# Attention phases of a four-layer kernel: query and key splits and value clips on VectorE, filler transposes at two waits, bias rows loaded one phase earlier

### What is the reference?

```python
# x: (4, 512, 512), 32 heads of 16
x = x + attn_a(layernorm(x))   # clip(qkv, -8, 8), layernorm of q and k, ALiBi, causal softmax, Wout
x = x + ffn(layernorm(x))      # 1376 wide, 4-bit codes, low-rank term
x = x + attn_b(layernorm(x))   # q, k, v with biases bq, bk, bv, causal softmax, Wo and bo
x = x + ffn(layernorm(x))

qkv = jnp.clip(jnp.einsum('bsd,ed->bse', hidden_states, Wqkv), -8.0, 8.0)
q, k, v = jnp.split(qkv, [512, 1024], axis=-1)
q = layer_norm(q, q_ln_w, q_ln_b); k = layer_norm(k, k_ln_w, k_ln_b)
scores = q @ k.T * 0.25 + slopes * (pos_k - pos_q)   # per head, causal
out = softmax(scores) @ v @ Wout.T
```

### Which lines change?

In the first attention VectorE does every `low`, two of them before the value weights' rest and the others between the normalisations; ScalarE evacuates the first three value tiles ahead of its roundings and the last one among them; VectorE clips the values in steps 0 and 1 of the loop, and the first two table operations move one step later (the third stays in step 3). GpSimd sets the constant value columns at its start. Where scores have several parts (all but the second attention of a long core), five filler transposes stand ahead of the wait for the maxima at the first and the last pair. In the first ffn the four bias rows of the second attention are loaded as soon as the last normalised tile has been transposed; before, they were loaded at the second attention's start.

```diff
-            WARM = (2, 20, 10, 8, 9, 3)
+            WARM = (2, 20, 10, 8, 9, 3, 5)
...
                     def turn_q_with_max(p):
                         dst = take_turn(("q2", p))
+                        if PARTS > 1 and p in (0, PAIRS - 1):
+                            keep_warm(pe, dst, WARM[6])
                         pe.wait_ge(s_max, head_unit(p, PARTS - 1, 1) + 1)
                         turn(dst, qp, NQ, p, q2_turned)
...
-                        for done, value, n in ((qk_ready, QK - 3, 12), (qk_ready, QK - 2, 14), (last_qk_ready, 1, 6)):
+                        for done, value, n in ((qk_ready, QK - 3, 12), (qk_ready, QK - 2, 14), (qk_ready, QK - 1, 6)):
                             pe.wait_ge(done, value)
                             keep_warm(pe, TURN_BANKS[1], n)
                         turn_k(0)
...
                         for u in range(4, QK):
                             evacuate(u)
-                        for u in range(2, QK):
+                        for u in range(QK, QK + 3):
+                            evacuate(u)
+                        for u in range(2, QK - 2):
                             high(u)
-                        for u in range(QK, UNITS - 2):
+                        for u in range(QK + 3, UNITS):
                             evacuate(u)
+                        for u in range(QK - 2, QK):
+                            high(u)
                     copy_k(0)
                     copy_q(0)
-                    if not is_b:
-                        for u in range(UNITS - 2, UNITS):
-                            evacuate(u)
...
                     def prepare_tables(s):
 
-                        if s == 1:
+                        if s < 2:
+                            for u in range(QK + s, UNITS, 2):
+                                clip_values(u)
+                        if s == 2:
                             dve.wait_ge(table_in, 16 * 16)
                             dve.tensor_tensor(tiny, scales, scales, ALU.mult).then_inc(table_step, 1)
-                        if s == 2:
+                        if s == 3:
...
                         clip_and_stats(1)
+                        for u in range(2):
+                            low(dve, u)
                         weights_rest(2)
                         for m in range(2, QK // 2):
                             clip_and_stats(m)
                         for m in range(1, QK // 2):
                             normalise_qk(m)
+                            if m >= 2:
+                                for u in (2 * m - 2, 2 * m - 1):
+                                    low(dve, u)
                         for u in (QK - 2, QK - 1):
-                            low(dve, u, last_qk_ready)
+                            low(dve, u)
...
                     if not is_b:
-                        for u in range(2):
-                            low(pool, u)
                         for m in range(2, QK // 2):
                             invert_pair(m)
-                        for u in range(2, QK - 2):
-                            low(pool, u)
...
-                    if not is_b:
-                        for u in range(QK, UNITS):
-                            clip_values(u)
...
+                    if not last_layer:
+                        sp.wait_ge(norm_sems["xn_turned"], after.count(TN - 1))
+                        for dst, src in BIASES:
+                            sp.dma_start(dst, bcast(src)).then_inc(biases_in, 16)
```

More of the change, by code:

```diff
@@ L155, in program @@
         EARLY_KEYS = 2
+        biases_in = sem_all("second_attention_biases_loaded")
         phase_left = sem_all("engines_past_phase")
@@ L397, in load_ffn_tables @@
                 sp.dma_start(bd_raw[rs * RANK:(rs + 1) * RANK, :], down_b_dram[part]).then_inc(bd_in, 16)
+        BIASES = [(xn[:, 3, :], a["bk"]), (xn[:, 2, :], a["bq"]), (xn[:, 0, :], a["bv"]), (xn[:, 1, :], a["bo"])]
         def attention(is_b):
@@ L448, in attention @@
                 bias_v, bias_out = rows_bc[:, 0, :], rows_bc[:, 1, :]
-                broadcasts = [(rows_bc[:, 2, :], a["bq"]), (rows_bc[:, 3, :], a["bk"]), (bias_v, a["bv"]),
-                              (bias_out, a["bo"])]
+                broadcasts = BIASES
             else:
@@ L486, in attention @@
             wo_in = sem("wo_loaded")
-            rows_in = sem("broadcasts_loaded")
+            rows_in = biases_in if is_b else sem("broadcasts_loaded")
             columns_set = sem("columns_set")
@@ L503, in attention @@
             qk_ready = sem("qk_ready")
-            last_qk_ready = sem("last_qk_ready")
             v_ready = sem("v_ready")
@@ L630, in projected, with low @@
                     return tmp[:, u % TMP, :]
-                def low(engine, u, done=qk_ready):
+                def low(engine, u):
                     i, g = PROJECTIONS[u]
@@ L638, in low @@
                     at = 2 * HD if g else HD
-                    engine.tensor_tensor(both[:, :, at:at + HD], src, both[:, :, 0:HD], ALU.subtract).then_inc(done, 1)
+                    engine.tensor_tensor(both[:, :, at:at + HD], src, both[:, :, 0:HD], ALU.subtract).then_inc(qk_ready, 1)
                 def sync(sp):
@@ L688, in sync @@
                         load_weights(1)
-                    for dst, src in broadcasts:
-                        sp.dma_start(dst, bcast(src)).then_inc(rows_in, 16)
                     if not is_b:
+                        for dst, src in broadcasts:
+                            sp.dma_start(dst, bcast(src)).then_inc(rows_in, 16)
                         load_weights(2)
@@ L788, in turn_k @@
                         if p == 0:
-                            pe.wait_ge(qk_ready, QK if is_b else QK - 2)
-                            if not is_b:
-                                pe.wait_ge(last_qk_ready, 2)
+                            pe.wait_ge(qk_ready, QK)
                             pe.wait_ge(setup_done, 1)
@@ L1235, in step, with clip_values @@
                             prepare_tables(s)
+                    def clip_values(u):
+                        i, _ = PROJECTIONS[u]
+                        dve.wait_ge(evac, u + 1)
+                        dve.tensor_scalar(v_aug[:, i, :, 0:HD], projected(u).rearrange("p (h d) -> p h d", d=HD),
+                                          CLIP, -CLIP, ALU.min, ALU.max).then_inc(v_ready, 1)
                     PIECES = 8
@@ L1392, in invert_pair, with set_value_columns @@
                                            ALU.pow).then_inc(u_inv, 1)
[L1394 to L1398, removed]
+                    def set_value_columns():
+                        pool.memset(v_aug[:, :, :, HD + 1:HW], 0.0).then_inc(v_set, 1)
+                        pool.memset(v_aug[:, :, :, HD], 1.0).then_inc(v_set, 1)
                     if not is_b:
@@ L1408, in gpsimd @@
                             before.invert(pool, i)
+                    if not is_b:
+                        set_value_columns()
                     pool.memset(kp[:, :, :, AUX:AUX + 2], 0.0).then_inc(columns_set, 1)
@@ L1451, in gpsimd @@
                             low(pool, u)
-                    pool.memset(v_aug[:, :, :, HD + 1:HW], 0.0).then_inc(v_set, 1)
-                    pool.memset(v_aug[:, :, :, HD], 1.0).then_inc(v_set, 1)
-                    if not is_b:
-                        for u in range(QK, UNITS):
-                            clip_values(u)
+                    if is_b:
+                        set_value_columns()
                     if is_b:
```

### Where does the old version spend its time?

The page is one execution under the profiler, slowest core; times in us unless marked ns, Lnnn a source line. Parts: engine busy times, 40 slices in busy tenths (PEclk is TensorE's granted clock), DMA queues, the critical chain, the costliest instruction groups (busy, mean ns, idle before and its releaser), DMA issues.

```text
span 389.9 us, 7093 instructions; the slowest of 8 cores (379.9 to 389.9 us)
## 1 busy us (share of the span) xinstructions
PE 357.7 (92%) x2632; PEld 243.8 (63%) x2632; DVE 224.9 (58%) x624; ACT 210.7 (54%) x428; POOL 76.2 (20%) x93
## 2 busy tenths in 40 slices
PE   5999978999999999998999999989799999998893
PEld 5788856655555554446465555677588666665682
DVE  3599969988788671028452445465224444433783
ACT  5464365877778874336743344415323766642761
POOL 4277470000000200003514310042670000000000
PEclk9999998999999996999999999999899999999997
DMA  6992002000000269400799320000430000183431
GB/s 184 231 194 34 2 1 108 2 3 0 2 2 3 66 172 234 57 0 0 181 375 265 109 49 2 1 0 3 106 108 2 2 2 3 28 201 49 137 101 35
DMA packets 30424, 29.73 MB, mean 76 GB/s; under 512 B 9840, under 2 KB 20592, under 8 KB 30128
## 3 DMA queue, kind: packets, MB, share of 16 engines
q1 hardware_dynamic: 30384, 29.21, 29.7%
HBM read 28.08 MB, written 1.11 MB: 75 GB/s over the span
## 4 chain that ended last, share of the span: by engine, by line
PE 48%; issue 20%; DVE 14%; ACT 7%; POOL 3%; DMA 3%; SPq 2%; PEldq 1%; PEld 1%; POOLq 0%; DVEq 0%
PE banks L1639 10%; PE banks L1668 6%; PE banks L782 5%; PE banks L867 5%; PE banks L830 4%; PE banks L896 3%; DVE banks L1205 3%; PE banks L775 3%; PE banks L846 2%; PE banks L1633 2%; PE banks L814 2%; PE banks L1656 2%; DVE late_a L1186 2%; ACT qkv_or_probs L1046 2%; DVE qkv_lo L1269 2%
## 5 line engine op out<-in xcount | busy, mean ns | idle before, releaser
L1046 ACT ACTIVATE qkv_or_probs<-banks 128x512 f32<-128x512 f32 x128 | 62.5, 544 | 16.1 <-PE banks L830 15.1
L1205 DVE CUSTOM_DVE_ANT_0 banks<-banks,tri_a 128x512 f32<-128x512 f32 (+3 forms) x128 | 59.4, 519 | 17.8 <-PE banks L846 17.5
L775 PE MATMUL banks<-qkv_hi,x_wide_parts 128*128 128x512 f32 x152 | 39.8, 399 | 3.5 <-DVE late_b L1198 2.2
L245 PE MATMUL banks<-ident 128*128 128x128 f32 x257 | 36.2, 286 | 6.6 <-POOL ident L1404 4.6
L1639 PE MATMUL banks<-x_parts,gate_up_codes 128*128 128x512 f16 (+1 forms) x176 | 41.8, 380 | 0.0
L245 PEld LDWEIGHTS banks<-ident 128*128 128x128 f32 x257 | 30.0, 146 | 9.7 <-POOL ident L1404 4.6
L775 PEld LDWEIGHTS banks<-qkv_hi,x_wide_parts 128*128 128x128 f32 x152 | 28.7, 192 | 10.4 <-issue 3.4
L830 PE MATMUL banks<-qkv_lo 64*128 64x128 f32 (+3 forms) x256 | 33.3, 338 | 0.0
L1030 ACT ACTIVATE qkv_lo<-banks 128x512 fp32r<-128x512 f32 x32 | 19.2, 600 | 22.6 <-PE banks L782 22.6
L297 POOL TENSOR_TENSOR norm_stats<-norm_stats,minus_half 128x1 f32<-128x1 f32 x13 | 7.2, 555 | 121.0 <-DVE norm_stats L292 120.9
L1205 DVE CUSTOM_DVE_ANT_0 banks<-banks,tri_b 128x512 f32<-128x512 f32 x32 | 21.6, 715 | 15.1 <-PE banks L846 15.1
(11 more groups left out here) (217 smaller groups left out, 693.0 us busy)
## 6 DMA issues: line engine op xcount, KB each, us to landing
wide<-in_down_q_t SPq DMA_DIRECT2D x20, 256.0 KB, 4.2
qkv_lo_or_heads<-in_Wqkv_t SPq DMA_DIRECT2D x12, 256.0 KB, 6.8
wide<-gate_up_b_parts SPq DMA_DIRECT2D x8, 352.0 KB, 7.8
wide<-in_gate_q_t SPq DMA_DIRECT2D x10, 256.0 KB, 5.9
wide<-in_up_q_t SPq DMA_DIRECT2D x10, 256.0 KB, 6.2
x<-in_x SPq DMA_DIRECT2D x4, 256.0 KB, 4.1
late_a<-in_Wout_t SPq DMA_DIRECT2D x1, 1024.0 KB, 4.9
qkv_lo_or_heads<-in_Wk_t SPq DMA_DIRECT2D x1, 1024.0 KB, 8.1
```

The lines of the kernel that those rows point to most:

```text
L245: pe.transpose(dst[:, 0:P], ident[:], ident[:])
L775: t = pe.matmul(dst, wide_parts[:, part, k, i * P:(i + 1) * P], ws[:, o, k, :], start=(part == 0 and ws is qkv_hi and k == 0), stop=(part ...
L1046: act.activation(probs[:, p % PROB_RING, h, o:o + w], room(("T", head_unit(p, part, h)))[:, 0:w], ACT.Exp).then_inc(p_ready, 1)
L1205: t = dve.tensor_tensor_reduce(out=src[:, o:o + w], in0=src[:, o:o + w], in1=tri[:, S - w:], scale=-1.0, scalar=BIG, op0=ALU.add, op1=ALU. ...
```

### What were the times without the change?

| | |
|---|---|
| time, median of 3 runs | 388.5 us (387.75 to 389.85) |
| the profiled execution's own time | 393.13 us |
| its span on the slowest core (core 7, long) | 389.9 us |
| spans of the long cores 1, 3, 5, 7 | 382.8, 384.2, 385.4, 389.9 us |
| their mean granted TensorE clock | 0.997, 0.996, 0.992, 0.977 |
| spans of the short cores 0, 2, 4, 6 | 380.0, 383.1, 384.0, 379.9 us |
| busy on core 7 | PE 92%, VectorE 58%, ScalarE 54%, GpSimd 20% |
| first attention on core 7 | 0 to about 180 us, its loop from 56 us |
| second attention on core 7 | from about 272 us, its projections to about 291 us |

### What was expected?

TensorE was taken as busy nine tenths of the span, so gains had to come from its waits or clock. The terms -1.8 -0.3 +0.6 -1.3 gave -2.8 us: 385.7 us, range 382.8 to 388.0.

### What happened to the run time?

The edit saved 0.55% of the run time.

The changed kernel took 387.73 us against 389.88 us for the kernel before (medians of 20 executions each): a ratio of 0.9945, 95% interval 0.9927 to 0.9963, so about 2.1 us or 0.55% faster. Now a short core ends last.

A forecast was written before the change was run, and what follows sets the result against it.

The forecast's parts named there:

- the slowest core is a long one: Premise for the whole kernel: a long core is the slowest, so the sum was made for long cores.
- The bias load: Second attention, long cores: rows loaded some 3 us earlier end TensorE's 1.75 us idle time; minus 1.8 us.
- The splits moved to VectorE: Ahead of the first loop: splits end up to 1.5 us sooner, fillers take most of it; net minus 0.3 us.
- Clips and tables in the first steps: Loop steps 0 to 3: nearly full VectorE gets four clips of 0.38 us and later, bunched tables; plus 0.6 us.
- The clock: Both maxima waits: fillers remove part of TensorE's clock falls; minus 1.3 us on the slowest core of a usual run.

### Why was the prediction right on the long cores and its gain a little too large in all?

The prediction was 2.8 us less, 385.7 us from a base of 388.5. The time fell by 2.15 us (ratio 0.9945 with an interval of 0.9927 to 0.9963; the forecast is a ratio of 0.9928), to 387.73 us from a base that over 20 executions is 389.88. The direction was right. The chance of 0.64 stood on a gain of more than 0.5%, and the interval of 0.37% to 0.73% lies on both sides of that.

The sum was near for the long cores: their mean span fell from 385.3 to 382.2 us, though its terms, as measured one by one, come to 4.0 us and not to 2.8 (below). The time differs from that because of two things that were not in the sum. The short cores became the last ones, which made the longest span about 2 us longer. And the time came 1.1 us closer to the longest span (3.1 us above it before, 2.0 after), which no run explains. That these two have opposite signs is luck, and so is a part of the nearness of 2.15 to 2.8 us.

**The cause of the measured outcome.** Two parts made the long cores faster: the bias rows' early load (1.8 us off their mean span when it was the only change) and the fillers at two waits (1.8 us lost again when they were taken out). Meanwhile the short cores' mean span grew from 381.8 to 383.2 us, and in 15 of 18 executions one of them ended last. They grew because ten more VectorE instructions in the long cores' branch moved the beginning of the short cores' branch ten places further on in VectorE's program. Placed there, VectorE on every short core stops for 3.1 to 4.9 us after four operations, waiting for nothing that the profile shows. Ten one-column instructions at the end of the long branch of the old kernel, which the short cores never run, brought the same stop (2.4 to 4.7 us, short cores plus 1.8 us). Eight of them in the changed kernel removed it (short cores minus 1.8 us, median 384.7 us).

That the stop is a fetch of instructions is an inference: the runs show that it hangs on the position. The traces also list transfers of the kind "instruction". Core 4 of the changed kernel, from 9.9 to 14.8 us, in which VectorE stood still:

```profile
q8 instruction: 1, 0.02, 1.5%
q14 instruction: 2, 0.02, 0.9%
```

On all eight short cores that stopped, a transfer of 8 KB of this kind ended 0.6 to 1.5 us before VectorE went on. But cores without a stop have such transfers at about the same time too, and the traces do not say which engine one is for.

The Trainium skill's "Runtime: NRT & Kernel Launch", section "Instruction fetch mechanics", says that instructions are fetched in blocks of 256 and that a taken branch breaks the sequential prefetch. The runs agree with the second part in that only the short cores stop, which jump over the long branch, and just behind the jump. The stop came behind four operations with the branch ten places later, and none was seen with the branch where it was or 18 places later. That would fit the end of a block right behind those four operations, but where the blocks end no run shows. The stop itself was 2.4 to 4.9 us long.

**The step that failed: "the slowest core is a long one".** This was read from a profile in which the slowest long core was at 389.9 us. But the other long cores were at 382.8 to 385.4 and the short ones at 379.9 to 384.0, so some 3 us off the long cores left only about 1 us to the short ones, and the stop used it up. No term of the sum was for the short cores. With the stop removed they ended at 381.4 us on average and the long ones at 382.4, and a long core ended last in 4 of 6 executions. The stop of up to 4.9 us cost the short cores 1.8 us of span. Before, the chain of a short core's first ffn went through weight transfers of 11.19 and 8.33 us; with the late start it had none of them, and the phase was about 3 us shorter. The second attention was about 0.8 us shorter too; it was so with the bias rows' early load alone as well.

**The bias load, forecast minus 1.8 us.** Right on average, and not the same on every long core as it was said. On one core VectorE's wait for the rows went from 8.51 to 5.44 us, so they still came late for VectorE, but TensorE's wait behind it vanished. This wait had been 0.68, 1.23, 1.75 and 2.15 us on the four long cores. The second attention took 83.9 us instead of 84.9, 85.5 and 85.9 on three of them. On the fourth it had taken 87.9, as there the clock was down in the projections that followed the wait. With the early load alone the long cores' mean span fell by 1.8 us.

**The splits moved to VectorE, forecast minus 0.3 us.** Right in mechanism, too small in size: the long cores reached the head transposes 1.1 us sooner (40.8 us after their first projection instead of 41.9). A pair of clips beside GpSimd's splits took 1.85 us and takes 0.75 alone, and VectorE ended the splits 2.8 us sooner (39.0 us after the first projection instead of 41.8 on core 7), where up to 1.5 was forecast. The Trainium skill's "SBUF — State Buffer", section "Terms", says that VectorE and GpSimd arbitrate for one port pair and that the loser blocks for the whole instruction; these two durations agree. The fillers took the rest, as said: all 32 ran in a row, 3.71 us, and the head transposes began 1.8 us after the last split. With 12 fillers the transposes started 39.1 us after the first projection, and the loop was not slower.

**Clips and tables in the first steps, forecast plus 0.6 us.** Right in size: the loop took 126.6 us on every long core where 125.9 had been the value without a clock fall, 0.7 us more. Without the fillers at the two waits it was 126.7 us where the clock held, and 126.6 to 126.7 with fewer fillers ahead of it. That it comes from VectorE's four clips and its later tables was read from the trace and not tried alone.

**The clock, forecast minus 1.3 us.** Right in kind, and somewhat more was there. The granted clock on the slowest core had been 0.84 and 0.74 over the stretches of the two waits, 11 and 13 us long. The prediction called this 1.8 and 3.4 us at less than full rate. As the lower level is half of the full one, it is twice that, 3.5 and 6.8 us at 1.2 GHz, and the loop of that core took 129.5 us, 3.6 more than without a fall. With the fillers the clock was 1.00 on all cores in these stretches. Without them it was 0.84 and 0.74 again on one long core, whose loop took 130.3 us, and the long cores lost 1.8 us on average.

What stays open: the bias load and the fillers alone come to 3.6 us on the long cores and the stages of splits and clips to 0.4 us more, while the change as a whole measured 3.1. A part can be the 0.9 us by which the sets of executions of the old kernel differ, and a part clock falls in other places, which cost single long cores 1.5 to 1.6 us in the profiled execution of the changed kernel. Open too is the 1.1 us outside the spans: with the bias load alone the time stayed 3.1 us above the longest span, in the changed kernel with the stop removed it was 1.8, and without the five fillers 2.5, so some of it comes with the fillers.

### What carries over to other kernels?

Where cores run different branches, make the sum for each kind of core and take the larger end: a gain on the slowest kind stops counting when the other kind becomes the slowest. Here the distance between the kinds was 3.5 us on average. When work ahead of a stage gets faster, the fillers that covered its waits become the wait: 20 of 32 could go without any loss of clock in the loop behind them. After adding instructions to one branch, look at the first operations of the other one for an idle time that nothing explains, and move its beginning by a few instructions.

### What did the runs show of the hardware?

- Where a branch's code lies changes when its engine can run it: the same VectorE instructions stopped for 2.4 to 4.9 us with their branch ten places later in the program, and not where it was before or 18 places later.
- Five transposes ahead of a wait can decide the clock behind it: over the 13 us that hold the last pair's wait (the long cores' TensorE idled 0.76 us there without them) the granted clock was 0.74 and 0.87 on two long cores and 1.00 on the two others; with them it was 1.00 on all.
- TensorE's clock fell to 1.2 GHz for 3.4 to 6.8 us on six of the eight short cores on which VectorE's stop held TensorE up. Their stops were 3.14 to 4.92 us long, those of the other two 2.38 and 2.43 us.
- A stop of 2.4 to 4.9 us at the start cost the short cores 1.8 us of span on average; a later phase, whose chain had gone through weight transfers, gave a part back.
